# An mLSTM cell: gate products in eight passes, half of q ahead of the output projection, gating on GpSimd later

### What does this kernel compute?

```python
x = x + 0.5 * ffn(layernorm(x))
x = x + mlstm(layernorm(x))
x = x + 0.5 * ffn(layernorm(x))

def mlstm(x):                     # 8 heads, q and k of 32, v of 64 per head
    q, k, v = x @ Wq.T, x @ Wk.T, x @ Wv.T
    o_preact = x @ Wog.T
    i_pre = 15 * tanh((x @ Wi.T + bi) / 15)
    f_pre = 15 * tanh((x @ Wf.T + bf) / 15)
    # over time, per head:
    #   m' = max(f + m, i);  C = exp(f + m - m') C + exp(i - m') k v^T;  n likewise with k
    #   h = (q C) / (max(|q n|, exp(-m')) + 1e-6)
    h_out = sigmoid(o_preact) * (layernorm(h) * ln_w + ln_b)
    return h_out @ Wout.T
```

### What was edited?

- The high and the low gate weights lie side by side in one tile, at columns 0 to 39 and 64 to 103 (what lies between is filled by one more copy). A pass multiplies both with one slice of `x`: four passes with `xt_hi`, four with `xt_lo`, into 104 partitions. ScalarE copies the lower rows to `gate_sum`, VectorE adds the upper ones, and the tanh reads `gate_sum`. This adds the product of low by low.
- The q projection is split. Its first half (`q_first`) stands ahead of the second output projection, behind a wait for the first residual; its second half opens the next step.
- `exponents(n + 1, 0)` moves from the start of the next step to a place ahead of the last residual.
- `og` has two buffers, and GpSimd makes both chunks' `ogw` and `ogb` at the end of the step.
- The tile `zeros` has one column and is broadcast.

```diff
 # gates, TensorE
-            GATE_PASSES = 3 * KD
+            GATE_PASSES = 2 * KD
 ...
-                k, part = i // 3, i % 3
-                s = slice(k * GATES, (k + 1) * GATES)
-                last = nc.tensor.matmul(gb[0:GATES, 0:TOK], w["gate"][1 if part == 1 else 0][:, s],
-                                        xt_lo[:, k] if part == 2 else xt_hi[:, k], start=(i == 0), stop=(i == GATE_PASSES - 1))
+                k = i % KD
+                last = nc.tensor.matmul(gb[0:LOW_AT + GATES, 0:TOK], w["gate all"][:, k], xt_hi[:, k] if i < KD else xt_lo[:, k],
+                                        start=(i == 0), stop=(i == GATE_PASSES - 1))
 # ScalarE and VectorE
+            def gate_low(n):
+                act.wait_ge(S["gates_done"], n.count(1, 1))
+                act.wait_ge(S["tanh_done"], n.count(2))
+                nc.scalar.activation(gate_sum[:, :], gb[LOW_AT:LOW_AT + GATES, 0:TOK], ACT.Copy).then_inc(S["gate_low_done"], 1)
+            def gate_add(n):
+                dve.wait_ge(S["gate_low_done"], n.count(1, 1))
+                nc.vector.tensor_tensor(gate_sum[:, :], gb[0:GATES, 0:TOK], gate_sum[:, :], ALU.add).then_inc(S["gate_sum_done"], 1)
 ...
-                    nc.scalar.activation(gate[:, i], gb[r:r + H, 0:TOK], ACT.Tanh, ...
+                    nc.scalar.activation(gate[:, i], gate_sum[r:r + H, :], ACT.Tanh, ...
 # q, TensorE: end of the step, and start of the next
                 if ln_ahead:
                     gates_and_first_scores(n + 2, f)
+                    pe.wait_ge(S["y_done"], n.count(2, 1))
+                    q_first(n + 2)
                 ...
                 out_proj(n, 1)
 ...
                 if ahead:
-                    pe.wait_ge(S["xt_lo_done"], f.count(2, 2))
-                    if n.offset:
-                        pe.wait_ge(S["y_done"], n.count(2, -1))
-                    q_proj(f)
-                if ahead:
+                    q_second(f)
                     pe.wait_ge(S["y_done"], n.count(2))
                     k_proj(f)
 # VectorE, end of the step
                 hot_evac(n, 1)
                 if ahead:
                     q_decayed(n + 1)
+                    if ln_ahead:
+                        gate_add(n + 2)
+                    exponents(n + 1, 0)
 ...
                 residual(n, 1)
 # GpSimd, and og in two buffers
                 h_rstd_of(n, 0)
-                if ahead:
-                    out_gate(n + 1, 0)
                 h_rstd_of(n, 1)
                 spread(n, 1)
                 if ahead:
-                    out_gate(n + 1, 1)
+                    for c in range(2):
+                        out_gate(n + 1, c)
 ...
-                act.wait_ge(S["ogw_done"], n.count(4, 2 * c))
-                nc.scalar.activation(og[:, :], og_bank[c][:, :], ACT.Tanh, scale=0.5).then_inc(S["og_tanh_done"], 1)
+                if not first:
+                    act.wait_ge(S["ogw_done"], (n + -1).count(4, 2 * c + 2))
+                nc.scalar.activation(og[:, c], og_bank[c][:, :], ACT.Tanh, scale=0.5).then_inc(S["og_tanh_done"], 1)
```

More of the change, by code:

```diff
@@ L95, in __init__ @@
         self.nc, self.slots, self.sources, self.halved = nc, slots, sources, halved
-        self.place = {}
+        self.place, self.grouped = {}, {}
         self.parts = [(k, slice(a, min(a + self.WIDTH, sources[k].shape[1]))) for k, a in order]
@@ L111, in slot, with target, source @@
         return self.slots[:, i % self.SLOTS, 0:cols.stop - cols.start]
+    def target(self, k, part, cols):
+        return self.place[k][part] if k in self.grouped else self.place[k][part][:, cols]
+    def source(self, i):
+        k, _ = self.parts[i]
+        return self.slot(i).rearrange("p (k c) -> p k c", c=self.grouped[k]) if k in self.grouped else self.slot(i)
     def load(self, act, i):
@@ L121, in high @@
         act.wait_ge(self.loaded[i % self.SLOTS], 16 * (i // self.SLOTS + 1))
-        self.nc.scalar.activation(self.place[k][0][:, cols], self.slot(i), ACT.Copy, scale=0.5 if k in self.halved else 1.0)\
+        if k in self.grouped:
+            between = self.place[f"{k} between"]
+            self.nc.scalar.activation(between, self.source(i)[:, :, 0:between.shape[2]], ACT.Copy)
+        self.nc.scalar.activation(self.target(k, 0, cols), self.source(i), ACT.Copy, scale=0.5 if k in self.halved else 1.0)\
             .then_inc(self.rounded, 1)
@@ L129, in low @@
         dve.wait_ge(self.rounded, i + 1)
-        self.nc.vector.scalar_tensor_tensor(self.place[k][1][:, cols], self.slot(i), 0.5 if k in self.halved else 1.0,
-                                            as_f32(self.place[k][0][:, cols]), ALU.mult, ALU.subtract).then_inc(self.split, 1)
+        self.nc.vector.scalar_tensor_tensor(self.target(k, 1, cols), self.source(i), 0.5 if k in self.halved else 1.0,
+                                            as_f32(self.target(k, 0, cols)), ALU.mult, ALU.subtract).then_inc(self.split, 1)
 def ffn_phase(nc, name, x_in, x_out, weights, staging, this, following, next_view, beside, stored, stored_before, at_act_end):
@@ L540, in mlstm_phase @@
     NS = T // TOK
-    GATES = 40
+    GATES, LOW_AT = 40, 64
     ROWS = 72
@@ L581, in mlstm_phase @@
         v1 = sb("v1", [P, 2, 2, H, DV1])
-        og = sb("og", [P, D])
-        gate = sb("gate", [H, 2, TOK])
+        og = sb("og", [P, 2, D])
+        gate, gate_sum = sb("gate", [H, 2, TOK]), sb("gate_sum", [GATES, TOK])
         m_run = sb("m_run", [H, TOK + 1])
         log_f, d_sum = sb("log_f", [H, TOK]), sb("d_sum", [H, TOK])
-        zeros = sb("zeros", [H, C])
+        zeros = sb("zeros", [H, 1])
         rows = sb("rows", [96, TOK])
@@ L608, in mlstm_phase @@
         names = """made stats_raw stats_done veps_done rstd_done xn_done turned xt_hi_done xt_lo_done
-            gates_done tanh_done chain keep_m_done rows_turned cols_done e_cols_done d_written d_wide_loaded e_d_loaded e_d_done
+            gates_done gate_low_done gate_sum_done tanh_done chain keep_m_done rows_turned cols_done e_cols_done d_written d_wide_loaded e_d_loaded e_d_done
             q_mm q_done q_hi_done q_lo_done k_mm k_done k_hi_done k_lo_done v_mm v_done og_mm og_tanh_done og_done ogw_done kt_mm k_w_done q_d_done
@@ L734, in out_gate @@
                     pool.wait_ge(S["ho_done"], (n + -1).count(2, c + 1))
-                nc.gpsimd.tensor_tensor(ogw[:, c], og[:, :], weights["ln_w"][:, :], ALU.mult).then_inc(S["ogw_done"], 1)
-                nc.gpsimd.tensor_tensor(ogb[:, c], og[:, :], weights["ln_b"][:, :], ALU.mult).then_inc(S["ogw_done"], 1)
+                nc.gpsimd.tensor_tensor(ogw[:, c], og[:, c], weights["ln_w"][:, :], ALU.mult).then_inc(S["ogw_done"], 1)
+                nc.gpsimd.tensor_tensor(ogb[:, c], og[:, c], weights["ln_b"][:, :], ALU.mult).then_inc(S["ogw_done"], 1)
             def spread(n, c):
@@ L784, in turn @@
                     nc.scalar.activation(xt_hi[:, 2 * b:2 * b + 2], xt_bank[b][:, :], ACT.Copy).then_inc(S["xt_hi_done"], 1)
+            def gate_low(n):
+                act.wait_ge(S["gates_done"], n.count(1, 1))
+                act.wait_ge(S["tanh_done"], n.count(2))
+                nc.scalar.activation(gate_sum[:, :], gb[LOW_AT:LOW_AT + GATES, 0:TOK], ACT.Copy).then_inc(S["gate_low_done"], 1)
             def gate_tanh(n):
-                act.wait_ge(S["gates_done"], n.count(1, 1))
+                act.wait_ge(S["gate_sum_done"], n.count(1, 1))
                 act.wait_ge(S["chain"], n.count(CHAIN))
                 for i, r in enumerate((0, 32)):
-                    nc.scalar.activation(gate[:, i], gb[r:r + H, 0:TOK], ACT.Tanh, bias=weights["gate_bias"][r:r + H, :],
+                    nc.scalar.activation(gate[:, i], gate_sum[r:r + H, :], ACT.Tanh, bias=weights["gate_bias"][r:r + H, :],
                                          scale=1.0 / CAP).then_inc(S["tanh_done"], 1)
@@ L811, in v_evac, with og_evac @@
                     .then_inc(S["v_done"], 1)
-            def og_evac(n, c):
+            def og_evac(n, c, first=False):
                 act.wait_ge(S["og_mm"], n.count(2, c + 1))
-                act.wait_ge(S["ogw_done"], n.count(4, 2 * c))
-                nc.scalar.activation(og[:, :], og_bank[c][:, :], ACT.Tanh, scale=0.5).then_inc(S["og_tanh_done"], 1)
+                if not first:
+                    act.wait_ge(S["ogw_done"], (n + -1).count(4, 2 * c + 2))
+                nc.scalar.activation(og[:, c], og_bank[c][:, :], ACT.Tanh, scale=0.5).then_inc(S["og_tanh_done"], 1)
             def og_finish(n, c):
                 act.wait_ge(S["og_tanh_done"], n.count(2, c + 1))
-                nc.scalar.activation(og[:, :], og[:, :], ACT.Copy, scale=0.5, bias=0.5).then_inc(S["og_done"], 1)
+                nc.scalar.activation(og[:, c], og[:, c], ACT.Copy, scale=0.5, bias=0.5).then_inc(S["og_done"], 1)
             def e_cols(n):
@@ L851, in front @@
                 act.wait_ge(weights["late_loaded"], 16 * weights["LATE"])
+                gate_low(n)
                 gate_tanh(n)
@@ L858, in front @@
```

(45 more changed lines are left out.)

### What did one profiled run look like?

How to read it: one execution, slowest core, us unless ns; L and a number is a source line. 1 busy time by engine, 2 the same in 40 slices (tenths; PEclk the granted TensorE clock), 3 DMA queues, 4 the chain that set the end, 5 groups by cost and what they waited for, 6 DMA issues and landing times. The chain is left out here.

```text
span 2106.0 us, 37208 instructions
## 1 busy us (share of the span) xinstructions
PE 2049.0 (97%) x12096; PEld 1733.6 (82%) x12096; DVE 1651.8 (78%) x3161; ACT 1222.3 (58%) x2411; POOL 559.6 (27%) x657
## 2 busy tenths in 40 slices
PE   6999999997999999999999999999997999999998
PEld 5888888886888888888888888888885888888886
DVE  6777777775888888888888888888886777777775
ACT  5877778784444444343444344443433777778776
POOL 3221222211232323333232323333333222122211
PEclk9999999999999999999999999999997999999999
DMA  4211212025555555656465555556463121122111
GB/s 159 95 60 60 80 80 80 40 94 152 153 163 172 154 174 150 182 151 170 145 169 161 153 177 154 175 149 177 150 170 106 61 81 60 60 80 80 60 40 60
DMA packets 102590, 254.60 MB, mean 121 GB/s; under 512 B 10416, under 2 KB 19136, under 8 KB 90640
## 3 DMA queue, kind: packets, MB, share of 16 engines
q1 hardware_dynamic: 97040, 244.16, 37.4%
q10 hardware_dynamic: 5328, 9.52, 1.5%
q0 software_dynamic: 176, 0.34, 0.0%
HBM read 169.83 MB, written 84.15 MB: 121 GB/s over the span
## 5 line engine op out<-in xcount | busy, mean ns | idle before, releaser
L403 DVE TENSOR_TENSOR ffn_h_lo<-ffn_hb,ffn_h_hi 128x512 fp32r<-128x512 f32 x512 | 353.1, 690 | 150.0 <-ACT ffn_h_hi L323 143.8
L319 ACT ACTIVATE ffn_hb<-ffn_hb,w_b 128x512 f32<-128x512 f32 x512 | 339.9, 664 | 83.6 <-PE ffn_hb L439 68.9
L323 ACT ACTIVATE ffn_h_hi<-ffn_hb 128x512 fp32r<-128x512 f32 x512 | 307.3, 600 | 16.3
L837 ACT ACTIVATE cell_wt<-cell_wt,cell_cols 128x128 f32<-128x128 f32 x512 | 160.3, 393 | 113.1 <-DVE cell_wt L1003 113.1
L1183 PE MATMUL cell_wb<-vo_hi,cell_xt_hi 128*128 128x512 f32 x384 | 158.5, 413 | 0.8 <-ACT cell_og L817 0.7
L747 POOL TENSOR_TENSOR cell_state_bd<-cell_state,w_head_mask 128x260 f32<-128x260 f32 x128 | 77.8, 629 | 301.8 <-DVE cell_state L1042 268.6
L1185 PE MATMUL cell_wb<-vo_lo,cell_xt_hi 128*128 128x512 f32 x384 | 151.2, 394 | 0.0
L1184 PE MATMUL cell_wb<-vo_hi,cell_xt_lo 128*128 128x512 f32 x384 | 150.5, 392 | 0.0
L282 POOL TENSOR_TENSOR ffn_xb<-x_first,w_b_half 128x512 f32<-128x512 f32 x64 | 86.1, 1377 | 236.2 <-DVE out_buffer L370 224.7
L282 POOL TENSOR_TENSOR ffn_xb<-ffn_x_odd,w_b_half 128x512 f32<-128x512 f32 x64 | 87.5, 1396 | 225.0 <-DVE out_buffer L370 225.0
L1299 PEld LDWEIGHTS cell_n_b<-cell_v,cell_a 128*128 128x128 f32 x1024 | 136.3, 194 | 9.9 <-DVE cell_a L1010 2.0
(11 more groups left out here) (194 smaller groups left out, 5884.6 us busy)
## 6 DMA issues: line engine op xcount, KB each, us to landing
cell_d_wide<-cell_d_scratch SPq DMA_DIRECT2D x32, 1024.0 KB, 5.3
cell_k_stack<-cell_k_scratch SPq DMA_DIRECT2D x96, 256.0 KB, 6.0
cell_q_stack<-cell_q_scratch SPq DMA_DIRECT2D x96, 256.0 KB, 8.2
x_after_ffn<-out_buffer SPq DMA_DIRECT2D x16, 1024.0 KB, 3.9
x_first<-x_after_ffn SPq DMA_DIRECT2D x32, 512.0 KB, 9.2
out_buffer<-x_after_ffn SPq DMA_DIRECT2D x32, 512.0 KB, 4.1
cell_q_scratch<-cell_q_parts SPq DMA_DIRECT2D x32, 512.0 KB, 2.8
cell_k_scratch<-cell_k_parts SPq DMA_DIRECT2D x32, 512.0 KB, 2.8
```

The costliest lines, as they stand in the source:

```text
L319: nc.scalar.activation(bank[:, :], bank[:, :], ACT.Gelu_apprx_tanh, bias=b1[:, j:j + 1]).then_inc(gelu_done, 1)
L323: nc.scalar.activation(h_hi[:, j % RING], bank[:, :], ACT.Copy).then_inc(h_hi_done, 1)
L403: nc.vector.tensor_tensor(h_lo[:, j % RING], h_bank[j % RING][:, :], as_f32(h_hi[:, j % RING]), ALU.subtract)\
L837: last = nc.scalar.activation(wt[:, g, j, c], wt[:, g, j, c], ACT.Exp, bias=cols[:, n.parity, c, r:r + 1])
```

### What were the times without the change?

| | |
|---|---|
| time, median of 3 | 2111.65 us (2109.41 to 2112.74) |
| profiled execution, its own time | 2107.77 us |
| its span in the profile | 2106.0 us |
| granted TensorE clock, mean | 0.991 |
| PE, PEld, DVE, ACT, POOL busy, whole span | 97%, 82%, 78%, 58%, 27% |
| PE, DVE, ACT, POOL busy from 700 to 1500 us (cell, 23.5 steps) | 795.2, 684.9, 347.2, 245.0 us |
| exponents (L1003), from 700 to 1500 us | 48 operations, mean 1218 ns |
| gate products (L1208), same stretch | 276 passes, mean about 0.28 us each |
| `ogw` and `ogb` on POOL (L735, L736), same stretch | 46 each, mean 1340 and 1286 ns |

### What happened to the run time?

Faster: a run takes 1.2% less time than it did.

The changed kernel takes 2085.73 us in the median (2082.63 to 2086.85) against 2111.2 us before: a ratio of 0.9877, with a 95% interval of 0.986 to 0.9894. That is 25 us less, at the upper end of what was forecast.

A forecast was written before the change was run, and what follows sets the result against it. TensorE was taken to set the pace: 15 us from fewer gate passes plus 5 us from a covered wait make 20, less 2 for VectorE hold-ups, 18 us off 2111.2. Forecast 2094 us, between 2085 and 2107.

The forecast's parts named there:

- a part that the forecast had counted only as a cost: GpSimd's four gating products, back to back from the state's spread onwards, might delay VectorE's first exponents; 2 us taken off.
- TensorE sets the pace: In the cell TensorE is busy almost without a gap, so what is taken from its queue should come off the time.
- TensorE's waits come to 4.0 us in 800: All waits are for `hot_lo` ahead of the second output projection; covering them saves 0.17 us a step, 5 us in all.
- Half of q covers a wait: Twelve q passes, 1.4 us, between gates and output projection cover the wait for `hot_lo`: 5 us in all.
- Four gate passes fewer: Gate products go from twelve passes to eight in each of 32 steps: 0.47 us a step, 15 us in all.
- 104 columns cost no more than 40: Gate passes of 40 columns and q passes of 128 both start 0.12 us apart, so 104 should cost no more.
- VectorE may be held up by GpSimd at the step's end: VectorE gains a 0.4 us addition and first exponents may wait a further microsecond; it just fits, 2 us off for exceptions.
- two terms: The forecast's savings on TensorE: 15 us from four fewer gate passes a step, 5 us from half of q covering the wait.

### Why the prediction came close, by a sum that was wrong

The main cause of the gain is a part that the forecast had counted only as a cost. In the kernel before, GpSimd's product `ogb` of the first chunk ran while VectorE computed the denominator of the second chunk. VectorE's addition of 1e-6 to that denominator, 8 elements a row, reads and writes SBUF and took 0.87 to 1.16 us there instead of 0.17. `hot_lo`, the low part of the turned cell output, which the output projection loads as weights, came that much later, and the weight loads of the first output projection waited 14.7 us for it in 23 steps (700 to 1500 us). With both chunks' products moved to the end of the step the addition takes 0.17 us and the wait is gone. Undoing this move alone in the changed kernel brought the time from 2085.7 to 2100.3 us and the step from 33.01 to 33.63 us. Leaving out the addition instead, with the products back in their old place, gave 2081.1 us and 33.01 us a step. So it is this one held operation that made the move worth 0.6 us a step.

The parts of the change lean on each other. Undone one at a time in the changed kernel, GpSimd's order cost 0.62 us a step, the half of q 0.46 and the eight gate passes 0.33, which is 1.41 together where the whole change gave 1.00. The exponents' new place was never undone alone, so its share is open.

Point by point:

- Forecast: TensorE sets the pace, so what leaves its queue comes off the time. Outcome: This held nearly: the steady step shortened by 1.00 us, 0.90 of it in the gates and around `hot_lo`. The rest is in passes that did the same work at a slightly shorter distance.
- Forecast: TensorE's waits come to 4.0 us in 800, all ahead of the second output projection, and half of q covers them: 5 us. Outcome: This is the step that failed, in place and size. The wait was ahead of the first output projection. The second one had none to speak of: with twelve passes of gates the stretch ahead of it took 1.70 us (1.75 with GpSimd's products late) when the projection followed and 1.75 us when q did. And 4.0 us was only what the matmul rows showed as idle; the modelled end of the matmul ahead hid the rest. The row of the weight loads, 14.7 us in the same 800, had the true size: 0.64 us a step, and the timeline gives 0.60.
- Forecast: Half of q covers a wait. Outcome: It does cover one, which the change itself makes. With the gates shorter, TensorE comes to the second output projection before `hot_lo` is ready; with q left whole the kernel took 2094.4 us, the weight loads waited 0.29 us a step, and the step was 33.47 instead of 33.01 us. With twelve passes of gates and GpSimd's products late there was no such wait to cover.
- Forecast: Four gate passes fewer are 0.47 us a step, 15 us, and 104 columns cost no more than 40. Outcome: The gates' stretch fell by 0.30 us, and putting the twelve passes back in the changed kernel cost 0.33 us a step, 7 us in the medians. A load of 104 columns takes 0.17 us where 40 took 0.115. Among themselves the passes still start 0.12 us apart, as forecast, but beside a score, whose own load takes 0.19, a pair repeats every 0.21 us instead of 0.18, and four of the eight passes stand there. That the longer load is what stretches the pair is argued from these durations, not tested by a run.
- Forecast: VectorE may be held up by GpSimd at the step's end: 2 us off. Outcome: The first exponents did stretch, from 1.22 to 1.98 us, and the addition of the gates took 0.41 us, but `q_d` fell from 1.8 to 1.2 us and VectorE still idled 0.79 us before the residual. Neither k nor anything else waited in the steady steps. The hold-up was real and cost nothing here; the one that had cost time, in the middle of the step, was the one taken away.
- Nothing was taken off for the ends of the phase. The 29 even steps gave 28.7 us; the two ends of the cell gave back some 3.5 us (three waits there grew from 5.2 to 10.0 us), which brought it down to 25.

The forecast of 2094 us within 2085 to 2107 held the measured 2085.7 by its very edge, because an omitted 17 us (0.60 us in 29 steps) made up for two terms that were each too large or in the wrong place. That was luck: with the gates as they measured (0.30 us in 29 steps, 9 us) and nothing for a wait ahead of the second projection, its own two terms come to 9 us and not to 20.

The Trainium skill, SBUF — State Buffer, section "Who interferes with whom", says that VectorE and GpSimd share a pair of SBUF ports as an exclusive lock: who comes second waits until the other's whole instruction is done, and `tensor_scalar` is among the operations that can take it. The trace of the kernel before agrees as to the waiting: `ogb` ran from 1027.62 to 1028.90 us, the addition started at 1027.87 and ended at 1028.92. That the addition took both ports is inferred from this; no row names the port. The same page has an operation with at most one input in SBUF, outside the modes that take both ports, pass untouched. Here too it agrees: the maximum before the addition has one input in PSUM and one in SBUF and took 0.17 us beside the product.

### What carries over to other kernels?

Read the waits of the weight loads beside those of the matmuls, and measure start to start across the place where a wait is suspected: a matmul's modelled end hides idle time after it. When GpSimd is moved, look at every small SBUF-to-SBUF operation of VectorE in the stretch it leaves, and ask what follows from it, before pricing those in the stretch it enters. And a filler between two dependent pieces is priced against the queue as the change leaves it, since shortening the work ahead of the wait makes the wait.

### What did the hardware show?

An operation of 8 elements a row took up to 1.16 us, seven times its usual 0.17, with nothing in the wait view to say so: it counts as busy time. On GpSimd the reverse is seen: `ogb` took 2.27 us beside VectorE's exponents against 1.28 alone. The q and k passes, the same instructions at the same granted clock of 1.00, start 0.113 us apart in some steps and 0.118 in others, 0.21 us over 48 of them; the cause is open. Loads of 40, 104 and 128 columns of weights took 0.115, 0.17 and 0.19 us.
